# Router logits inside the projection, expert blocks in pairs, gathers issued further ahead

### What does this kernel compute?

```python
h = patches(x) + pos                                    # 800 x 192
h = layernorm(h + channel_attention(h) @ Wproj + bproj)
# mixture of experts: 8 experts, hidden width 768, two experts for each token
probs = softmax(h @ Wg)
top_vals, top_idx = top_k(probs, 2)
gates = sum(one_hot(top_idx) * top_vals)
y_e = relu(h @ W1[e] + b1[e]) @ W2[e] + b2[e]
h = layernorm(h + sum_e gates[:, e] * y_e)
# then self-attention with 12 heads, and a second attention with low-rank expert
# adapters, each followed by a layernorm
```

### Which lines change?

- The router logits are computed from the sums ahead of the norm: the projection's weights and the residual's identity get 8 more columns each, which hold their product with the mean-free router weights. The picks are made from these unscaled logits right after the projection; the softmax takes them times rstd later, behind the row lists. The turn of x_tok and the logit matmuls are gone.
- The first norm's last step goes from VectorE to ScalarE, from PSUM, after the logits have been read.
- Expert blocks are computed in pairs: heads, tails, tails, heads; then both turns of the next pair, then both outputs.
- Gathers are issued two blocks further ahead in GpSimd's stream, as soon as the row buffer has been turned. Zero fills and weight splits are spread over the blocks.
- The expert's second bias lies in the weight load (192 more columns, 1256 KB instead of 1160 KB a block) and is added as the block's result leaves PSUM. The gates' turn and the bias matmuls of before are gone.
- The norm after the experts: statistics of pairs 0 and 1, their norm, then pairs 2 and 3.

```diff
 B1_AT = OUT_AT + HC * C
-WCOLS = B1_AT + 16
+B2_AT = B1_AT + 16
...
-CONSTS = [("ident", 128), ("mask1", HQ), ("iota8", E)]
+LW = C + 2 * E
+RUN = CB + E
+RES_A, RES_B = 2 * RUN, RUN
+LOGIT_AT = 2 * RUN - E
+CONSTS = [("ident", 128), ("mask1", HQ), ("iota8", E), ("wp0ta", 256), ("wp0tb", 256), ("resa", RES_A), ("resb", RES_B)]
 MOEC = [("tri", 128), ("every", 128), ("iota128", 128), ("ids", 3 * PICKS), ("thr", THR), ("before", (E + 1) * E), ("over", E),
         ("iota_blk", NBLK), ("spare_row", NBLK)]
 EXACT = 3 * 128 + 3 * PICKS
...
                 if j >= WBUF:
-                    sp.wait_ge(y_ready, j - WBUF + 1)
+                    sp.wait_ge(ys_done, j - WBUF + 1)
                 load(weights(j), io["wt"][e], w_in[j % WBUF])
 
...
+                    if layer == 0:
+                        pool.tensor_tensor(shift_back[:, ts], neg_mean[:, ts], rstd[:, ts], ALU.mult).then_inc(shift_back_ready, 1)
+                        pool.wait_ge(shift_back_ready, pair + 1)
 
             rsqrt(0)
             pool.wait_ge(proj_ready, TT)
-            fill(v_bd[:, :, :, :], 0.0, vbd_zero)
-            fill(p1[:, :, :, :, N:32], 0.0, vbd_zero)
-            fill(ob[CB:CB + 1, :], 1.0, vbd_zero)
-            fill(hwT[:, :], 0.0, vbd_zero)
-            fill(lam[:, :, :, :], 1.0, vbd_zero)
-            fill(xpa[:, :], 0.0, vbd_zero)
-            fill(xpb[0:CB, :], 0.0, vbd_zero)
-
-            def split_wqk():
-                pool.wait_ge(wqk_cast, 2)
+
+            def split_wqk_heads():
+                pool.wait_ge(wqk_cast, 1)
                 pool.tensor_tensor(wqk_lo[:, :], wqk1a, wqk_hi[:, :].bitcast(F32), ALU.subtract).then_inc(wqk_split, 1)
                 pool.wait_ge(wqk_split, 1)
+
+            def split_wqk_ends():
+                pool.wait_ge(wqk_cast, 2)
                 pool.tensor_tensor(wqk_tail[CB:128, :], wqk1b, wqk_tail[0:CB, :].bitcast(F32), ALU.subtract).then_inc(wqk_split, 1)
                 pool.wait_ge(wqk_split, 2)
 
@@ -567,19 +578,34 @@
 
             pool.wait_ge(rows_out, 16 * PAIRS)
             pool.wait_ge(from_ready, 1)
-            for j in range(XBUF):
+            for j in range(XBUF + 2):
                 gather(j)
             pool.wait_ge(to_ready, 1)
             for j in range(NBLK):
-                if j + XBUF < NBLK:
-                    gather(j + XBUF)
+                if j + XBUF + 2 < NBLK:
+                    gather(j + XBUF + 2)
                 scatter(j)
-                if j == 3:
-                    split_wqk()
+                if 1 <= j < 9:
+                    fill(v_bd[:, B // 8 * (j - 1):B // 8 * j, :, :], 0.0, vbd_zero)
+                if j == 9:
+                    split_wqk_heads()
+                if j == 10:
+                    split_wqk_ends()
+                if j == 11:
+                    fill(p1[:, :, :, :, N:32], 0.0, vbd_zero)
+                    fill(lam[:, :, :, :], 1.0, vbd_zero)
+                if j == 12:
+                    fill(ob[CB:CB + 1, :], 1.0, vbd_zero)
+                if j == 13:
+                    fill(hwT[:, :], 0.0, vbd_zero)
+                if j == 14:
+                    fill(xpa[:, :], 0.0, vbd_zero)
+                if j == 15:
+                    fill(xpb[0:CB, :], 0.0, vbd_zero)
             pool.wait_ge(y_ready, NBLK)
             fill(qT[:, :, :, HALF:HALF + 8], 0.0, vbd_zero)
             fill(xt_lo[CB:128, :].bitcast(F32), 0.0, vbd_zero)
-            rsqrt(1)
+            rsqrt(1, range(2))
 
             def low_parts(n):
 
...
             low_parts(0)
+            pool.wait_ge(x_split, 2)
+            rsqrt(1, range(2, PAIRS))
             place_values(0, 0, 0, 16)
...
-                pe.matmul(out[:, 0:CA], xpa[:, cols], ident, start=(t % 2 == 0), stop=False, skip_group_check=True)
-                pe.matmul(out[:, CA:C], xpb[0:CB + 1, cols], ident[0:CB + 1, 0:CB], start=False, stop=False, skip_group_check=True)
+                out = sum_out(t)
+                pe.matmul(out[:, 0:RES_A], xpa[:, cols], res_a, start=(t % 2 == 0), stop=False, skip_group_check=True)
+                pe.matmul(out[:, LOGIT_AT:LW], xpb[0:CB + 1, cols], res_b, start=False, stop=False, skip_group_check=True)
 
             def project0(t):
...
                 mm.then_inc(proj_ready, 1)
 
+            def centre():
+
+                pe.matmul(ps[:, 7, 480:480 + E], minus_mean[:, :], wg0a, start=True, stop=False)
+                pe.matmul(ps[:, 7, 480:480 + E], minus_mean[0:CB + 1, :], wg0b, start=False, stop=True).then_inc(centre_ready, 1)
+
+            def gate_projection():
+
+                pe.wait_ge(centred, 2)
+                for s in range(2):
+                    part, out = slice(128 * s, 128 * s + 128), ps[:, 7, 488 + E * s:488 + E * s + E]
+                    pe.matmul(out, wp0ta[:, part], res_a[:, LOGIT_AT:RES_A], start=True, stop=False)
+                    mm = pe.matmul(out, wp0tb[:, part], res_b[:, 0:E], start=False, stop=True)
+                mm.then_inc(wp_gated, 1)
+
             pe.wait_ge(w0_in, 32)
+            centre()
...
-            def turn_pair(p):
-
-                if p == 0:
-                    keep_busy(1, 2)
-                for t in range(2 * p, min(2 * p + 2, TT)):
-                    n, at = rows(t), 128 * (t % 2)
-                    pe.wait_ge(x_ready, t + 1)
-                    pe.transpose(ps[:, X_BANK[p], at:at + n], x_tok[0:n, t, 0:CA], ident[0:n, 0:n])
-                    mm = pe.transpose(ps[:, X_BANK[p], 256 + at:256 + at + n], x_tok[0:n, t, CB:C], ident[0:n, 0:n])
-                mm.then_inc(x_turned, 1)
-                if p < PAIRS - 1:
-                    keep_busy(1, 2)
-
-            def logits(p):
-
-                pe.wait_ge(xab_done, p + 1)
-                for t in range(2 * p, min(2 * p + 2, TT)):
-                    cols = slice(128 * t, 128 * t + 128)
-                    pe.matmul(ps[:, 2, E * t:E * t + E], xa[:, cols], wg0a, start=True, stop=False)
-                    mm = pe.matmul(ps[:, 2, E * t:E * t + E], xb[:, cols], wg0b, start=False, stop=True)
-                return mm
-
-            for p in range(PAIRS):
-                turn_pair(p)
-                if p >= 1:
-                    logits(p - 1)
-            logits(PAIRS - 1).then_inc(logits_ready, 1)
-
             pe.wait_ge(wlate_in, 32)
-            keep_busy(3, 3, 384)
+            keep_busy(1, 4, 384)
             pe.wait_ge(moec_cast, 1)
             pe.wait_ge(picks_ready, 1)
...
-
-            pe.wait_ge(gates_ready, 1)
...
-                mm = pe.transpose(ps[0:E, t // 4, 128 * (t % 4):128 * (t % 4) + n], gates[0:n, t, :], ident[0:n, 0:n])
-            mm.then_inc(gT_ready, 1)
...
-                for t in range(2 * p, min(2 * p + 2, TT)):
-                    mm = pe.matmul(ps[0:rows(t), BIAS_BANK[p], C * (t % 2):C * (t % 2) + C], gatesT[:, 128 * t:128 * t + rows(t)], b2r,
-                                   start=(t % 2 == 0), stop=True, skip_group_check=True)
-                mm.then_inc(b2_ready, 1)
-
-            keep_busy(3, 1, 384)
-            pe.wait_ge(gT_done, 1)
-            for p in range(PAIRS):
-                bias_out(p)
...
+            keep_busy(1, 6, 384)
             for i in range(PICKS):
                 if i % TT == 0:
                     pe.wait_ge(onehot_ready, i // TT + 1)
...
-            keep_busy(3, 4, 384)
+            keep_busy(1, 4, 384)
...
@@ -886,22 +884,29 @@
                 pe.transpose(ps[:, bank, 0:128], xs[:, j % XBUF, 0:CA], ident)
                 pe.transpose(ps[0:CB, bank, 128:256], xs[:, j % XBUF, CA:C], ident).then_inc(xs_turned, 1)
 
-            def block_in(j):
+            def block_free(j):
+
+                pe.wait_ge(w_in[j % WBUF], 16 * (j // WBUF + 1))
+                wait(pe, hid_done, j - 1)
+
+            def block_heads(j, opens):
+
+                w = weights(j)
+                pe.wait_ge(xg_done, 3 * j + 1)
+                for k in range(HC):
+                    mm = pe.matmul(hidden_out(j, k), w[:, 128 * k:128 * k + 128], xga[:, j % 2, :],
+                                   start=(opens and k % HALF_HC == 0), stop=not opens, skip_group_check=True)
+                return mm
+
+            def block_tails(j, opens):
 
                 w = weights(j)
                 pe.wait_ge(xg_done, 3 * (j + 1))
-                pe.wait_ge(w_in[j % WBUF], 16 * (j // WBUF + 1))
-                if j < 2:
...
                     tail = slice(TAIL_AT + 128 * k, TAIL_AT + 128 * k + 128)
-                    pe.matmul(hidden_out(j, k), w[0:CB, tail], xgb[0:CB, j % 2, :], start=False, stop=True, skip_group_check=True)
-                    mm = pe.matmul(hidden_out(j, HALF_HC + k), w[CB:128, tail], xgb[CB:128, j % 2, :], start=False, stop=True, skip_group_check=True)
-                mm.then_inc(z_ready, 1)
+                    pe.matmul(hidden_out(j, k), w[0:CB, tail], xgb[0:CB, j % 2, :], start=(opens and k == 0), stop=not opens, skip_group_check=True)
...
@@ -916,14 +921,20 @@
                 mm.then_inc(y_ready, 1)
 
```

(160 more changed lines are left out.)

88 lines of the change are left out of this document (43 added, 45 removed).

### Where does the old version spend its time?

How to read it: one execution, slowest core, us unless ns; L and a number is a source line. 1 busy time by engine, 2 the same in 40 slices (tenths; PEclk the granted TensorE clock), 3 DMA queues, 4 the chain that set the end, 5 groups by cost and what they waited for, 6 DMA issues and landing times.

```text
span 316.4 us, 6715 instructions
## 1 busy us (share of the span) xinstructions
PE 284.7 (90%) x2630; PEld 233.3 (74%) x2630; DVE 165.0 (52%) x491; ACT 122.5 (39%) x352; POOL 119.4 (38%) x181
## 2 busy tenths in 40 slices
PE   8979989999999499999999888878788899999991
PEld 8957688756999499999999447765666765767780
DVE  3887878485222021221220294666876756374765
ACT  4768673310524224234324006576323201762330
POOL 8771204906246604433422225612733200154211
PEclk9979999677999879999999999997999999999998
DMA  7999901502388839889210410000000000000002
GB/s 258 368 424 338 293 21 52 178 2 57 111 271 314 242 123 313 283 297 318 63 32 16 118 64 2 0 2 2 2 3 2 0 2 1 3 0 2 2 2 78
DMA packets 10115, 36.86 MB, mean 117 GB/s; under 512 B 1595, under 2 KB 5563, under 8 KB 7292
## 3 DMA queue, kind: packets, MB, share of 16 engines
q1 hardware_dynamic: 8163, 32.50, 29.9%
q0 software_dynamic: 1920, 3.93, 4.1%
HBM read 33.24 MB, written 3.19 MB: 115 GB/s over the span
## 4 chain that ended last, share of the span: by engine, by line
PE 66%; DVE 13%; issue 6%; DMA 5%; POOL 4%; ACT 4%; SPq 0%; POOLq 0%; DVEq 0%; ACTq 0%
PE ps L914 12%; PE ps L898 8%; PE ps L902 5%; PE ps L934 4%; PE ps L969 4%; PE ps L652 4%; DMA xs<-x_rows,from_row 3%; PE ps L1083 3%; PE ps L945 2%; PE ps L955 2%; PE ps L779 2%; PE ps L980 2%; PE ps L679 1%; PE ps L981 1%; PE ps L763 1%
## 5 line engine op out<-in xcount | busy, mean ns | idle before, releaser
L1703 DVE COPY ys<-ps 128x192 f32<-128x192 f32 x20 | 7.2, 358 | 71.0 <-PE ps L914 71.0
L566 POOL DMA_INDIRECT y_rows<-ys,to_row x20 | 19.8, 988 | 55.3 <-DVE ys L1703 55.0
L1274 ACT ACTIVATE hid<-ps,w1t 128x128 f32<-128x128 f32 x72 | 19.9, 375 | 50.5 <-PE ps L903 50.5
L652 PE MATMUL ps<-w1a,consts 128*128 128x384 f32 x84 | 35.2, 551 | 1.3 <-DVE h_tok L1564 1.3
L605 POOL COPY v_bd<-v_f 32x192 f32<-32x192 f32 x64 | 22.4, 351 | 35.6 <-ACT v_f L1153 31.8
L535 POOL TENSOR_TENSOR rstd<-veps,neg_half 128x2 f32<-128x2 f32 (+1 forms) x16 | 10.6, 660 | 47.9 <-DVE veps L1580 47.9
L914 PE MATMUL ps<-w1t,hid 128*128 128x192 f32 x144 | 26.6, 335 | 0.0
L560 POOL DMA_INDIRECT xs<-x_rows,from_row x20 | 19.6, 978 | 13.7 <-DVE from_row L1666 8.0
L652 PEld LDWEIGHTS ps<-w1a,consts 128*128 128x128 f32 x84 | 16.8, 213 | 10.3 <-issue 3.3
L914 PEld LDWEIGHTS ps<-w1t,hid 128*128 128x128 f32 x144 | 23.1, 190 | 1.5
L1747 DVE TENSOR_REDUCE st<-ps 128x24 f32<-128x600 f32 (+2 forms) x24 | 11.2, 467 | 22.1 <-PE ps L945 22.0
(11 more groups left out here) (285 smaller groups left out, 697.3 us busy)
## 6 DMA issues: line engine op xcount, KB each, us to landing
w1t<-in_wt SPq DMA_DIRECT2D x12, 1160.0 KB
w1t_mid<-in_wt SPq DMA_DIRECT2D x3, 1160.0 KB
w1t_top<-in_wt SPq DMA_DIRECT2D x3, 1160.0 KB
pat<-in_pat SPq DMA_DIRECT2D x6, 496.0 KB, 6.1
w1t_low<-in_wt SPq DMA_DIRECT2D x2, 1160.0 KB
w1a<-in_w1a SPq DMA_DIRECT2D x1, 1322.0 KB
y<-y_rows SPq DMA_DIRECT2D x6, 192.0 KB, 3.8
w1b<-in_w1b SPq DMA_DIRECT2D x1, 835.2 KB
```

What stands on the lines that cost most here:

```text
L566: pool.indirect_dma_start(io["y_rows"], bass.IndirectOffsetOnAxis(to_row[:, j:j + 1], 0), ys[:, b, :], None).then_inc(scattered[b], 16)
L652: pe.matmul(ps[:, bank, 0:width], ident, w1a[:, 0:width] if width > 128 else ident, start=True, stop=True)
L1274: ins = act.activation(hid[:, j % 2, 128 * k:128 * k + 128], hidden_out(j, k), ACT.Relu, bias=weights(j)[:, B1_AT + k:B1_AT + k + 1])
```

### How fast was the old version?

| | |
|---|---|
| median of 3 runs | 316.67 us (313.57 to 325.6) |
| profiled execution | 318.28 us, span in its profile 316.4 us |
| busy shares of the span | TensorE 90%, its weight loads 74%, VectorE 52%, ScalarE 39%, GpSimd 38% |
| granted clock, mean of the span | 0.952 of full speed |
| 40 to 60 us | TensorE busy 18.92 of 20.00, clock 0.94 |
| 60 to 70 us | TensorE busy 9.37 of 10.00, clock 0.67 |
| 70 to 80 us | TensorE busy 9.29 of 10.00, clock 0.77 |
| 90 to 100 us | TensorE busy 10.00 of 10.00, clock 1.00, DMA share 0.87 at 302 GB/s |
| 100 to 110 us | TensorE busy 6.40 of 10.00, clock 0.93, DMA share 0.85 at 261 GB/s |
| 110 to 120 us | TensorE busy 9.46 of 10.00, clock 0.73, DMA share 0.43 at 145 GB/s |
| one expert block, from one scatter to the next in the undisturbed stretch | 4.57 us |

### What was predicted before the run?

Blocks were taken as TensorE-bound at 4.57 us each, with two stretches of waits to shorten. 316.7 - 7.4 - 6 - 1 - 0.5 + 0.5 + 2 gave about 304, with the clock 303 us, range 295 to 311.

### Faster or slower?

The edit saved 5.1% of the run time.

The changed kernel takes 299.82 us (median of 10 runs, 297.56 to 305.5) where the kernel before takes 317.77 us in the same comparison (313.57 to 325.6). The ratio is 0.9489, 95% interval 0.9435 to 0.9543: about 16 us. All ratios in this document leave out the executions in which the chip granted the core a lower clock, while the medians include them, and the profiled execution before is one that they leave out (granted clock 0.952, after 0.995). The profiled execution after took 297.56 us, its span is 295.8 us; the one before took 318.28 us with a span of 316.4 us. So the two traces lie 20.6 us apart, some 4 us more than the ratio gives.

What follows compares the result with a forecast made beforehand.

Steps and rivals of the forecast that it cites:

- The router logits: Between projection and expert picks: logits in the projection's columns let picks start when the projection ends, saving 7.4 us.
- the extra columns: In and after the projection: eight extra columns and a few small matmuls ahead cost about 0.5 us.
- The hole at the late gather: Expert blocks: separating both weight splits and issuing gathers ahead removes TensorE's 4.1 us wait and slowed block, 6 us back.
- The second gather of a pair comes late: Expert pairs: second gather issued behind the pair's first scatter, about 3 us before its turn; 2 us charged, including larger weights.
- What I feared: Every pair's second gather lands late, TensorE stands some 2 us in each of ten pairs, clock falls; about 320 us.
- Pairing: Expert blocks: pairs save some changes between 128-row and 64-row matmuls, counted as 1 us.
- Weights 8% larger: Expert blocks: weight loads grow by 8% beside the late second gathers; covered by the same 2 us charge.
- The norm order: Norm after the experts: the new order gives 0.5 us.
- The clock: Between picks and first expert block: the clock may stay up, giving another 1 us or so.

### Why was the prediction right, and where its sizes were off?

The prediction was 303 us, range 295 to 311; measured are 299.82 us. Direction and range hold. The 16 us have three causes of similar size: gathers issued early enough for their landing, expert blocks in pairs, and an earlier start of the experts. Step by step, in ratios to the kernel before: with its gathers alone issued six blocks ahead 0.9857 (312.01 us); the changed kernel with single blocks, which adds to that the early logits, the spread fills and the rest of the change, 0.9697 (305.26 us); the changed kernel with its pairs 0.9489 (299.82 us). That is about 4.5, 5 and 6.5 us. Each step is uncertain by 2 to 4 us, so which is the largest isn't shown.

That the sum came within 3.2 us is partly luck. It was too low by 3 us or more for the pairs and charged 2 us for a loss that didn't occur, and against that it counted some 1.5 us too much for the late gather, 0.5 us for the norm order that gave nothing, and the whole 7.4 us of the logits, about half of which would have been lost had the zero fills stayed where they were. The 0.5 us that it charged for the extra columns don't show: the projection's chain ends at 50.96 us instead of 51.43 us.

**The router logits, predicted 7.4 us: right in the place, incomplete in the path.** The prediction let the picks start when the projection ends. They start 6.6 us earlier in the trace (52.17 instead of 58.80 us), not 7.4, because VectorE first finishes the statistics of a pair of tiles (0.64 + 0.26 us and two small steps). Another 1.1 us come from the steps up to the row lists: the five of the gates were moved behind them, about 1.2 us, and the statistics of the last pair of tiles came in, 0.7 us, while the picks have fewer steps. So the first gather starts 7.7 us earlier. What the sum left out are the zero fills. In the kernel before they ended at about 64 us, ahead of row lists that were ready at 71 us, and cost nothing. With lists ready at 63.4 us they would have stood in the way: with the fills put first again, the first gather starts at 67.46 instead of 64.28 us and the kernel takes 304.13 instead of 299.82 us. So the fills' spreading, which the sum gave no term, is worth about 4 us of the 16: without it 3.2 of the 7.7 us that the experts start earlier would be gone, and in the one trace of that kernel the first block also ran at a granted clock of 0.50 and cost 1.8 us more. With pairs and the earlier gathers taken back too, the early logits gave 0.7% of the time.

**The hole at the late gather, predicted 6 us: size near, cause half right.** In the trace before TensorE stood 4.1 us, up to 110.5 us, for the rows of one block. The step that failed is to put this late gather down to the two weight splits alone that GpSimd does ahead of it. In the kernel before with only the splits set apart the time was 315.61 us, ratio 1.0037, no change. Gathers take long beside the weight loads: 7.6 us from issue to landing for the late one in the kernel before, 7.9 and 8.1 us with the splits apart, 7.1 us with pairs and gathers four ahead, all at a DMA share of 0.84 to 0.97. The first gather landed after 2.4 to 2.9 us, and one behind the last weight loads, at a share of 0.24, after 3.85 us. No run took the weight loads away, so that they are the reason is argued from these rows. And the kernel before gives a gather 7.0 us, from its issue to the turn of its rows:

```profile
90.07 0.97 POOL L560 DMA_INDIRECT xs<-x_rows,from_row  x1 [0.30 <-issue]
...
97.08 0.27 PE L886 MATMUL ps<-consts,xs 128*128 128x128 f32 x1
```

It ran on the edge, and the splits pushed one gather over: of the 4.1 us wait they are 3.7 us, since without them this gather would have been issued at 99.2 us instead of 102.94 us (an estimate, 0.3 us behind the scatter's end), and the rest is a landing longer than the 7.0 us. With the gathers alone issued six blocks ahead, and the splits left where they were, no wait on a gather is left from 80 us on, 20 blocks take 91.7 instead of 98.1 us, and the kernel takes 312.01 us, ratio 0.9857 (0.9781 to 0.9933), about 4.5 us. The chain of waits before, 7.55 us for one gather, had shown the long landing; I read the number as the splits' consequence.

**The second gather of a pair comes late, predicted cost 2 us: it didn't occur.** The prediction gave the second gather of each pair some 3 us between issue and turn. That is a turn one pair too early for gathers issued six blocks ahead. In the changed kernel the gather of block 9 is issued at 87.16 us and turned at 99.62 us, 12.5 us later, and the even block's at 83.04 us, 16.4 us ahead of its turn. No wait on a gather is left:

```profile
87.16 0.98 POOL L571 DMA_INDIRECT xs<-x_rows,from_row  x1 [0.27 <-POOL v_bd L500]
...
99.62 0.27 PE L884 MATMUL ps<-consts,xs 128*128 128x128 f32 x1
```

What I feared is what happens without the gathers ahead: paired blocks with gathers four ahead took 322.87 us, with 16.0 us of waits in six places. So pairing without the earlier gathers would most likely have made the kernel slower; the kernel before with pairs alone was not run.

**Pairing, predicted 1 us: too small.** A pair takes 8.75 us against 9.15 us, 4 us over the ten pairs, and with single blocks in the changed kernel the time is 305.26 us, ratio 0.9697 instead of 0.9489, which is 2.1% or about 6.5 us. Both say more than 1 us, and the 2.5 us between them lie within the uncertainty of the ratios. I had no row for what a change from one kind of matmul to the other costs; it could have been read from the starts of the tails, 0.21 us behind the first where the others lie 0.11 us apart.

**Weights 8% larger, part of the 2 us: nothing.** DMA is busier (a share of 0.97 instead of 0.87 at 90 to 100 us), yet no matmul waits for weights.

**The norm order, predicted 0.5 us: nothing.** From the last result to the first matmul of the next attention it is 16.97 us before and 16.87 us after. The norm of the second pair starts 12.3 us behind the last result (168.35 us) instead of 14.4 us, so 2.2 us earlier, but TensorE stands in its own filler and turns the pair 14.9 us behind the last result in both traces. Chain of waits of the changed kernel, 140 to 205 us:

```profile
167.47 0.29 DVE x_tok L1612
167.81 0.33 PE ps L694
168.25 0.18 PE ps L694
168.54 2.58 PE ps L680 x8
171.59 0.67 ACT xpa L1164 x2
```

The 8 filler matmuls, issued only to keep TensorE busy, end only behind the tile they were to bridge to: x_tok of the second pair was written by 169.0 us, and its turn starts at 170.96 us.

**The clock.** The prediction gave 1 us to it. The profiled execution before had a granted clock of 0.72 from 60 to 80 us and the one after 1.00, but the other kernels with early logits had 0.74 to 0.91 there, so the clock of one execution is not the change's. A low clock there costs only where it lasts into the blocks. In the trace before it was back at 1.00 when the first heads started at 76.4 us. With the fills put first, and with all three put back (single blocks, later gathers, fills first), it was still 0.50, and the first block lost 1.8 and 2.2 us.

The early logits with all the rest put back gave 0.1 to 4.2 us by the ratio. Their first heads start 3.9 us earlier and the blocks, which still have the late gather, take 99.0 us, as long as before (98.1 us). So the earlier start alone can be the whole gain, and the runs don't show whether part of it is lost again.

### What carries over to other kernels?

Measure a transfer's time from issue to use in the stretch where it runs, beside the other traffic, and compare it with the room that the schedule leaves it; a schedule that leaves exactly that much breaks at the first small delay, and a work item put in front of the issue will look like the cause. When a chain is shortened by several microseconds, list what used to end inside it for free on the other engines, since it becomes the next thing waited for. Reordering for one engine (pairs for TensorE) changes how far ahead the loads must be issued, and the two belong in one change.

### What did the runs show of the hardware that was not expected?

- A gather of 128 rows of 768 bytes landed 2.4 to 2.9 us after its issue at the start of the blocks (DMA share 0.26 at 66 GB/s in the kernel before, 73 to 76 us), and after 6.4 to 8.1 us beside weight loads (DMA share 0.84 to 0.97). An estimate from the Trainium skill, "DMA: Bandwidth & Descriptors", section Anatomy of one DMA (about 2.0 us and the bytes at 436 GB/s), is 2.2 us; the gathers at the start agree roughly, and the ones beside weight loads took three to four times that.
- The same blocks with the same matmuls in another order take 4% less: 8.75 us for two blocks instead of 9.15 us, at a granted clock of 1.00 in both.
- Some waits in TensorE's stream were followed by a lower granted clock and some were not. In the paired kernel with gathers four ahead the waits of 1.6 and 2.5 us at 83 and 95 us left it at 1.00 (80 to 100 us), and with those of 3.3 to 3.4 us it was 0.86 from 100 to 110 us and 0.83 from 120 to 140 us. Its blocks took 24 us more than those of the changed kernel, with 16 us of waits among them. In the kernel with single blocks, later gathers and fills first a wait of 1.9 us was followed by heads of 2.38 us instead of 1.34 us.
